# A 16-head self-attention taken two batches at a time, with query and key projections in split precision

### What does this kernel compute?

```python
for i in range(2):                      # tokens s:e = 0:128, 128:256
    h = einsum('od,bdl->bol', Wqkv[i], z1ss[:, :, s:e])
    h = h + einsum('od,bdl->bol', Winj[i], u1ss[:, :, s:e])
w_heads = concatenate(chunks, axis=2)   # [16, 3 * 1024, 256]
q, k, v = split(w_heads, 3, axis=1)
score = einsum('bndi,bndj->bnij', q + r_w_bias, k) / 8
prob = softmax(score, axis=-1)
attn_vec = einsum('bnij,bndj->bndi', prob, v)          # [16, 1024, 256]
x = einsum('od,bdl->bol', Wo, attn_vec) + bo + z1ss
m, var = mean(x, axis=1), var(x, axis=1)               # over 128 channels
return (x - m) * rsqrt(var + 1e-5)
```

### Which lines change?

- Two batches are worked on together: a slot is two heads of one batch, 16 slots a pair of batches. A projection of q or k makes 128 features for both batches (256 moving columns for each half of the tokens).
- The weights of q and k are split once, and the inputs once for a pair of batches, into high and low float32r halves, and each product of a q or k projection becomes three float32r products. v and the output product stay float32.
- q is projected three slots, k two slots ahead of the first scores that read them. q and k are kept for two groups of 128 features, not for all eight.
- The output product is done in four parts (slots 2, 3, 8, 9), for 512 columns; the layer norm follows in slots 10 to 12.
- At the layer's start, eight pieces of the weights (128x1024 each) get their high half by ScalarE and their low half by VectorE (four) and GpSimd (four).
- The next layer's weights go where the split weights' originals were; its MLP's weights are loaded one layer later.

```diff
-    J_GROUPS = [("q", 0), ("k", 0), ("q", 1), ("v", 0, 0), ("k", 1), ("v", 1, 0), ("q", 2), ("k", 2), ("v", 0, 1), ("q", 3), ("v", 1, 1), ("k", 3)]
-    EARLY = {6: 0, 7: 1}
-    FIRST = {0: 2, 1: 4, 2: 6, 3: 7, 4: 9, 5: 11}
-    SECOND = {0: 3, 1: 5, 3: 8, 4: 10}
-    TAIL_SLOT = {2: WO, 3: MEAN, 4: VAR, 5: BCAST}
+    H, D, L, B2 = 16, 64, 256, 2
+    NB2 = NB // B2
+    SLOTS, NN = M * B2, H * B2
+    FIRST = {}
+    for t in range(M):
+        FIRST[(2 * t - 3) % SLOTS], FIRST[(2 * t - 2) % SLOTS] = ("q", t), ("k", t)
+    EARLY = SLOTS - 3
+    V_SLOTS = [14, 15, 0, 1, 4, 5, 6, 7]
+    WO_SLOTS = [2, 3, 8, 9]
+    TAIL_SLOT = {9: WO, 10: MEAN, 11: VAR, 12: BCAST}
+    PIECES, BY_DVE = M, 4
...
             def project(b, kind):
...
-                    for mm in range(2):
-                        f0 = (0 if kind[0] == "q" else H * D) + (2 * kind[1] + mm) * P
-                        for s in range(2):
-                            o = bank[:, mm * L + s * P:mm * L + (s + 1) * P]
-                            pe.matmul(o, w["wq"][s][:, f0:f0 + P], z[:, p, s * P:(s + 1) * P], start=True, stop=False)
-                            last = pe.matmul(o, w["wi"][s][:, f0:f0 + P], u[:, p, s * P:(s + 1) * P], start=False, stop=True)
+                    for s in range(2):
+                        o = bank[:, s * L:(s + 1) * L]
+                        for n, (m_hi, m_lo) in enumerate(((z_hi, z_lo), (u_hi, u_lo))):
+                            s_hi, s_lo = (tile[:, 2 * s + n, f0:f0 + P] for tile in (w_hi, w_lo))
+                            m_hi, m_lo = (tile[:, p, s].rearrange("p b t -> p (b t)") for tile in (m_hi, m_lo))
+                            pe.matmul(o, s_hi, m_hi, start=(n == 0), stop=False)
+                            pe.matmul(o, s_hi, m_lo, start=False, stop=False)
+                            last = pe.matmul(o, s_lo, m_hi, start=False, stop=(n == 1))
...
+            def output(b, part):
+                if part == 0:
+                    pe.wait_ge(l_used, per_batch(b, NL, WO + 1))
+                    pe.wait_ge(c_used, per_batch(b, M, M + 1))
+                for t in range(2 * part, 2 * part + 2):
+                    last = pe.matmul(LB[:], w["wo"][:, t, :], attT[:, t, :], start=(t == 0), stop=(t == M - 1))
...
# ScalarE, before and after the slots of the first step
+                if b is None and new is not None:
+                    high_of_weights(0)
+                    high_of_inputs(new)
+                    high_of_weights(1)
...
+                    if b is not None and new is not None and slot == 9:
+                        high_of_inputs(new)
+                if b is None and new is not None:
+                    for n in range(2, PIECES):
+                        high_of_weights(n)
```

More of the change, by code:

```diff
@@ L848, in sem @@
             return sems.new("l1_" + name)
[L850 to L854, removed]
+        w_hi, w_lo = (sb(n, [P, 4, 2 * H * D], F32R) for n in ("w_hi", "w_lo"))
+        z, u = (sb(n, [P, 2, 2, B2, P]) for n in ("z", "u"))
+        z_hi, z_lo, u_hi, u_lo = (sb(n, [P, 2, 2, B2, P], F32R) for n in ("z_hi", "z_lo", "u_hi", "u_lo"))
+        attT = w["spare"].rearrange("p (m l) -> p m l", m=M)
+        q_full = sb("q_full", [P, 2, B2, P])
+        v = sb("v", [P, B2, 2, H * D])
+        q_hi, q_lo, k_hi, k_lo = (sb(n, [P, 2, 2, B2, P], F32R) for n in ("q_hi", "q_lo", "k_hi", "k_lo"))
         bias8 = sb("bias8", [P, M])
         prob, probT = sb("prob", [P, 4, 2, L]), sb("probT", [P, 2, 2, L])
[L857 to L859 removed]
+        negmax, rowsum, rinv = (sb(n, [P, NN, 2]) for n in ("negmax", "rowsum", "rinv"))
+        x1, xc, sq, out = (sb(n, [P, B2 * L]) for n in ("x1", "xc", "sq", "out"))
+        var, rstd, diag = sb("var", [P, 4]), sb("rstd", [P, 4]), sb("diag", [P, 4, P])
         J = [st.enter_context(nc.psum_tensor(f"l1_J{i}", [P, 512], F32)) for i in range(2)]
@@ L892, in load @@
                     sp.wait_ge(x1_ready, per_batch(last_use, 1, 1))
-                sp.dma_start(z[:, parity(b), :], src[index(b)]).then_inc(zu_loaded[parity(b)], 16)
-                sp.dma_start(u[:, parity(b), :], ctx_in[index(b)]).then_inc(zu_loaded[parity(b)], 16)
+                for to, ap in ((z, src), (u, ctx_in)):
+                    for bb in range(B2):
+                        sp.dma_start(to[:, parity(b), :, bb, :], of_pair(ap, b)[bb].rearrange("p (s t) -> p s t", s=2)).then_inc(zu_loaded[parity(b)], 16)
             def store(b):
                 sp.wait_ge(out_ready, per_batch(b, 1, 1))
-                sp.dma_start(dst[index(b)], out[:]).then_inc(stored, 16)
+                for bb in range(B2):
+                    sp.dma_start(of_pair(dst, b)[bb], out[:, bb * L:(bb + 1) * L]).then_inc(stored, 16)
             load(0, None)
             load(1, None)
-            with sp.Fori(0, NB // 2 - 1) as reg:
+            with sp.Fori(0, NB2 // 2 - 1) as reg:
                 for half in range(2):
@@ L934, in project @@
-                last.then_inc(j_ready, 1)
[L936 to L941, removed]
+                    _, bb, s, c = kind
+                    cols = slice(c * 512, (c + 1) * 512)
+                    pe.matmul(bank[:], z[:, p, s, bb, :], w["v"][:, 2 * s, cols], start=True, stop=False)
@@ new lines, in project @@
+                    last = pe.matmul(bank[:], u[:, p, s, bb, :], w["v"][:, 2 * s + 1, cols], start=False, stop=True)
+                else:
+                    t = kind[1]
+                    if isinstance(b, int) and b == 0:
+                        split_weights(2 * (t // 2) + (kind[0] == "k"))
+                    f0 = (H * D if kind[0] == "k" else 0) + t * P
+                    for s in range(2):
[6 more added lines that the diff above has]
+                            last = pe.matmul(o, s_lo, m_hi, start=False, stop=(n == 1))
@@ L942, in scores @@
+                last.then_inc(j_ready, 1)
+            def scores(b, slot):
+                t, bb = slot // B2, slot % B2
+                if bb == 0:
+                    pe.wait_ge(q_lo_ready, per_batch(b, M, t + 1))
+                    pe.wait_ge(k_ready, per_batch(b, M, t + 1))
+                pe.wait_ge(exp_done, per_batch(b, NN, 2 * slot + 2))
                 for it in range(2):
-                    tokens = slice(it * P, (it + 1) * P)
                     for term, (qs, ks) in enumerate(((q_hi, k_hi), (q_hi, k_lo), (q_lo, k_hi))):
@@ L946, in scores, with transposes @@
                             rows = slice(D * i, D * i + D)
-                            last = pe.matmul(S[i][:, it, :], qs[rows, p, tokens], ks[rows, p, :], start=(term == 0), stop=(term == 2))
+                            last = pe.matmul(S[i][:, it, :], qs[rows, t % 2, it, bb, :], ks[rows, t % 2, :, bb, :], start=(term == 0), stop=(term == 2))
                             if it == 1 and term == 2:
                                 last.then_inc(scores_ready, 1)
-            def transposes(b, p):
+            def transposes(b, slot):
                 for i in range(2):
-                    n = 2 * p + i
-                    pe.wait_ge(prob_ready, per_batch(b, H, n + 1))
-                    pe.wait_ge(probT_ready[i], per_batch(b, SLOTS, p + 1))
+                    n = 2 * slot + i
+                    pe.wait_ge(prob_ready, per_batch(b, NN, n + 1))
+                    pe.wait_ge(probT_ready[i], per_batch(b, SLOTS, slot + 1))
                     for jt in range(2):
@@ L959, in transposes, with attend @@
                     last.then_inc(t_ready, 1)
[L961 to L966, removed]
+            def attend(b, slot):
+                t, bb = slot // B2, slot % B2
+                if t % 4 == 0:
+                    pe.wait_ge(v_ready, per_batch(b, 8, 4 * (t // 4) + 2 * bb + 2))
+                if bb == 0:
+                    pe.wait_ge(c_used, per_batch(b, M, t + 1))
@@ L973, in attend @@
                 last.then_inc(pv_done, 1)
+            def output(b, part):
[4 more added lines that the diff above has]
+                    last = pe.matmul(LB[:], w["wo"][:, t, :], attT[:, t, :], start=(t == 0), stop=(t == M - 1))
+                if part == len(WO_SLOTS) - 1:
+                    last.then_inc(l_ready, 1)
@@ L975, in into_l @@
             def into_l(b, g):
                 pe.wait_ge(l_used, per_batch(b, NL, g + 1))
[L977 to L982, removed]
+                if g == MEAN:
+                    last = pe.matmul(LB[:], ones[:], x1[:], start=True, stop=True)
@@ L983, in into_l @@
                 elif g == VAR:
                     pe.wait_ge(sq_ready, per_batch(b, 1, 1))
-                    for c in range(2):
+                    for c in range(4):
                         last = pe.matmul(LB[:, c:c + 1], sq[:, c * P:(c + 1) * P], ones[:, 0:1], start=True, stop=True)
@@ L993, in step @@
             def step(old, b, new):
-                for p in range(SLOTS):
+                for slot in range(SLOTS):
+                    which = new if early(slot) else b
                     if b is not None:
[L996 to L1003, removed]
```

(162 more changed lines are left out.)

190 lines of the change are left out of this document (93 added, 97 removed).

### What does the profiler show before the change?

One profiled execution on the slowest core, in us unless ns is written; L12 is line 12 of the kernel. 1 busy time (PEld: TensorE's weight loads), 2 busy tenths in 40 slices (PEclk: granted clock), 3 DMA queues, 4 the chain that ended last, 5 costly groups with the idle time before them and its releaser, 6 DMA issues. The chain is left out here.

```text
span 2976.9 us, 52186 instructions
## 1 busy us (share of the span) xinstructions
PE 2682.2 (90%) x18488; PEld 2227.6 (75%) x18488; DVE 1609.7 (54%) x3218; ACT 1329.6 (45%) x4012; POOL 939.9 (32%) x902
## 2 busy tenths in 40 slices
PE   5777766999999999997999788999999999999969
PEld 3655655777777777765777677898998899999858
DVE  4889885454544545444666445544445544444444
ACT  1222221555555555553655434444444444444434
POOL 2334332444444444343455202221212322121110
PEclk9889886999999999998999898999999999999989
DMA  5121121000000000001000123000000000000021
GB/s 199 52 70 43 50 71 43 22 8 7 9 6 9 8 9 8 9 5 38 28 28 30 49 69 101 15 22 8 29 8 22 14 17 22 8 15 1 15 80 49
DMA packets 67530, 96.49 MB, mean 32 GB/s; under 512 B 8976, under 2 KB 52768, under 8 KB 66208
## 3 DMA queue, kind: packets, MB, share of 16 engines
q1 hardware_dynamic: 66032, 84.40, 9.4%
q0 software_dynamic: 1328, 9.96, 0.9%
HBM read 79.67 MB, written 14.68 MB: 32 GB/s over the span
## 5 line engine op out<-in xcount | busy, mean ns | idle before, releaser
L1121 POOL TENSOR_TENSOR l_prob<-l_prob,l_rinv 128x512 f32<-128x512 f32 x256 | 263.8, 1042 | 456.1 <-DVE l_rinv L1054 456.1
L1174 ACT ACTIVATE l_prob<-l_S,l_negmax 128x256 f32<-128x256 f32 x512 | 236.0, 473 | 126.9 <-DVE l_negmax L1050 123.1
L2389 ACT ACTIVATE l_k<-l_J,columns 128x512 f32<-128x512 f32 x128 | 88.1, 688 | 355.7 <-PE l_J L1990 355.5
L2256 DVE TENSOR_TENSOR l_att_lo<-l_C,l_att_hi 128x512 fp32r<-128x512 f32 x128 | 88.6, 692 | 261.4 <-ACT l_att_hi L2410 261.4
L2403 ACT ACTIVATE l_prob<-l_S,l_negmax 128x129 f32<-128x129 f32 x512 | 181.6, 368 | 88.9 <-DVE l_negmax L2241 81.3
L932 PE MATMUL l_J<-l_z,region 128*128 128x128 f32 x1024 | 212.7, 290 | 8.0 <-DMA l_u<-ctx_dram 8.0
L2328 POOL TENSOR_TENSOR l_learned<-l_prob,l_rinv 128x4 f32<-128x4 f32 x128 | 26.3, 205 | 613.0 <-DVE l_rinv L2252 610.5
L1060 DVE COPY l_probT<-l_T 128x512 f32<-128x512 f32 x128 | 88.6, 692 | 214.1 <-PE l_C L972 206.7
L933 PE MATMUL l_J<-l_u,region 128*128 128x128 f32 x1024 | 199.5, 277 | 0.0
L2236 DVE TENSOR_SCALAR l_q<-l_J,l_bqs 128x512 f32<-128x512 f32 x128 | 95.7, 748 | 164.2 <-PE l_J L1990 164.2
L1478 POOL TENSOR_TENSOR l_prob<-l_prob,l_rinv 128x512 f32<-128x512 f32 x128 | 133.1, 1041 | 162.4 <-DVE l_rinv L1434 160.3
(11 more groups left out here) (310 smaller groups left out, 7702.9 us busy)
## 6 DMA issues: line engine op xcount, KB each, us to landing
region<-v_dram SPq DMA_DIRECT2D x32, 512.0 KB, 4.9
hidden<-l_out SPq DMA_DIRECT2D x32, 128.0 KB, 1.7
region<-l_wq_dram POOLq DMA_DIRECT2D x2, 1536.0 KB, 10.9
region<-l_wi_dram POOLq DMA_DIRECT2D x2, 1536.0 KB, 14.1
l_x<-x_dram SPq DMA_DIRECT2D x8, 256.0 KB
v_dram<-l_v SPq DMA_DIRECT2D x16, 128.0 KB, 1.9
l_x_again<-x_dram SPq DMA_DIRECT2D x8, 256.0 KB
hidden<-l_out SPq DMA_DIRECT2D x8, 256.0 KB, 5.6
```

What stands on the lines that cost most here:

```text
L1121: pool.tensor_tensor(pr, pr, rinv[:, n, :].unsqueeze(2).broadcast_to([P, 2, L]), ALU.mult).then_inc(prob_ready, 1)
L1174: last = act.activation(prob[:, n % 4, it, :], S[n % 2][:, it, :], ACT.Exp, bias=negmax[:, n, it:it + 1], accum_out=rowsum[:, n, it:it + 1])
```

### How long did it take before?

| what | value |
|---|---|
| median of 3 runs | 2978.64 us (2974.67 to 2978.75) |
| profiled execution, own time | 2978.72 us |
| its span | 2976.9 us |
| busy over the whole span | PE 2682.2 us, DVE 1609.7, ACT 1329.6, POOL 939.9 |
| this layer: first to last row maximum (L1050) | 524.1 to 1330.7 us |
| in the layer, 1020 to 1100 us: PE, DVE, ACT, POOL busy | 78.34, 38.31, 45.04, 35.82 us of 80; granted clock 1.00 |
| start of the layer: first projection (L932) | 515.06 us, after 7.98 us of idle PE that a load ended |

### What happened to the run time?

The edit cost 0.77% of the run time.

The changed kernel took 3000.07 us (median of 4 runs, 2997.04 to 3002.62) beside 2976.74 us (median of 4 runs, 2974.67 to 2978.75) for the kernel before on the same chip: a ratio of 1.0077, 95% interval 1.0061 to 1.0093. It is slower by about 23 us, where 44 us less were forecast.

The account below looks back on a forecast made before the run. TensorE was taken to bound the layer; 47 us from split projections plus 20 from the wait for k, minus 23 of added costs, gave 44 us less: 2934 us, range 2908 to 2962.

Parts of the forecast that it names:

- an estimated 1 us a pair, 8 us: Input splits in slots 9 and 10, where VectorE also has the norm: 1 us a pair, 8 us added.
- The strongest way to slower: Shifted evacuations lengthen the softmax chain 1.3 us in each of 128 slots; time near 3027 us; chance of slower 0.05.
- TensorE bounds the layer: In the layer TensorE is busy 78.34 of 80 us, so work removed comes off almost one for one.
- The split projections save 47 us: Each of 128 q or k projections falls from 1.89 to 1.52 us, saving 47 us.
- The wait for k goes away, 20 us: TensorE's waits for k's low half, 20 us over the layer, nearly all vanish by projecting two and three slots ahead.
- The start, 11 us: At the layer's start, splitting delays the first projection 3 us; high and low halves on ScalarE and GpSimd add 8 us.
- The end, 4 us: The layer's drain now has the output product and norm of two batches, adding 4 us.

Follow-up runs that it names:

- the fastest full version: Changed kernel with the inputs' high halves moved to slot 11 and low halves right after slot 12's two maxima, nothing left out: 2955.07 us.

### Why was the prediction wrong?

**The main cause.** The kernel was 23 us slower, and not 44 us faster, above all because of a load that could not be issued in time. The changed kernel splits the next pair's inputs on ScalarE in slot 9, while the same slot's residual sum must first release the buffer that these inputs are loaded into. The load is issued at 792.79 us, ScalarE idles 5.47 us for it, the exponentials wait behind, TensorE idles 4.35 us and then runs at half its clock. Three slots take 25 us instead of 18, in each of six pairs. With nothing changed but the places of the splits (the high halves two slots later, the low halves in a gap of VectorE two slots later) the kernel took 2955.07 us in place of 3000.07, and was 0.79% faster than before. With the splits left in place but the residual, and so the load's wait, taken out, it took 2964.83 us. So about 35 of the 45 us are the late load, and by subtraction about 10 the place of the splits beside the layer norm.

**The step that failed.** The prediction took the splitting of the inputs as work: "an estimated 1 us a pair, 8 us", for VectorE with its layer norm in slots 9 and 10. It priced the operations and not what they wait for. As work the price was about right: with the load's wait taken out, the three slots were 1.2 us longer than without a split. But what this term stood for cost 45 us, and nothing where the splits had a free place (17.95 us for the three slots, against 17.93 in the last pair, which has no split). The rows to see it were there in part: the order in the diff, with the sum that frees the buffer in slot 9 and the split in slot 9, and the kernel before, in which the same load had from slot 2 to slot 6 to land. The strongest way to slower was told as a longer chain of exponentials in each of 128 slots; the exponentials did hold TensorE up, but for over 4 us in one slot of each of six pairs, by a load, and nowhere else for more than 1.3 us.

**TensorE bounds the layer: right.** With the float32 products put back into the q and k projections, most slots grew by 0.30 us and the kernel by 29 us. That an engine is busy 98% of the time says that its work is worth removing; it does not say that new waits on the other engines will be hidden.

**The split projections save 47 us: right in kind, too large.** A projection went from 1.89 to 1.53 us as forecast. But measured alone, with float32 products over the same 256 columns, the difference is 0.30 us a slot, 38 us for 128 of them, and 29 us in the time. A slot with a v projection went from 6.49 to 6.14 us, 0.35 us, of which some is then the pairing of the batches and not the split.

**The wait for k goes away, 20 us: right, but half was given back.** The wait of 16.4 us in 660 us, for the low half of k, is not seen after. The layer norm of 512 columns put in a new one: TensorE waits 10.0 us in the layer for the diagonal of inverse deviations, up to 2.4 us at a time.

**The start, 11 us: too small.** The first projection came 4.1 us later (3 forecast), the first scores 6.3 us later. The weight pieces cost more than the 8 us given to them: with six of eight pieces not split, the first pair's slots 0 and 1 were 12.6 us shorter, and the time 10.9 us.

**The end, 4 us: too small.** From the last scores to the next layer's first matmul it is 40.56 us after (1340.76 to 1381.32) against 29.50 us before (1329.12 to 1358.62), 11 us more where 4 were forecast. The step from the output product to the next one, the mean, grew by 5.5 us, the rest of the norm by 2.1, and the stretch from its last product to the next layer by 3.2. The output product of two batches took 8.78 us, against 3.69 us for one batch. Most of that is its doubled columns: eight products of 512 columns, at the 0.86 us from start to start that two of them show elsewhere in the layer (527.64 and 528.50), make an estimated 6.9 us. The rest is the lower clock that it began at, as the windows show (granted clock last but two):

```profile
1350.60:1354.00 3.40, 3.35 (x4) 1.51 (x5) 0.00 (x0) 0.00 (x0) 0.00 (x0) 0.50 0.00 0
1354.00:1359.50 5.50, 5.42 (x13) 2.09 (x11) 0.04 (x1) 0.00 (x0) 0.00 (x0) 1.00 0.00 0
```

The rows of the changed kernel's end:

```profile
1348.78 1.08 PE L1014 MATMUL l_C<-l_probT,l_v 128*64 128x256 f32 x8 [1.22 <-DVE l_probT L1110]
1350.65 8.78 PE L1022 MATMUL l_L<-region 128*128 128x512 f32 x16 [0.79 <-ACT region L1264]
1360.39 1.13 PE L1029 MATMUL l_L<-l_x,mean_of 128*128 128x512 f32 x2 [0.97 <-DVE l_x L1117]
1363.11 1.02 PE L1033 MATMUL l_L<-mean_of,l_sq 128*128 128x1 f32 x8 [1.59 <-ACT l_sq L1292]
1366.53 2.04 PE L1037 MATMUL l_L<-l_diag,full 128*128 128x128 f32 x8 [2.40 <-DVE l_diag L1132]
```

The sum closes roughly. Less: 38 us by the split products and 19 us by the wait for k. More: 45 us by the input splits, about 17 us at the start (6.3 + 10.9), 11 us at the end, 10 us in the layer norm. That makes 26 us more, where 23 were measured. That it closes so well is partly luck: with the 29 us that the split products showed in the time it would be 35 us more, the start and the norm's wait overlap other terms, and the end and the norm were read from traces and not tried alone. With the input splits put right the kernel gained 23 us on the one before, still only half of the 44 forecast; the start, the end and the norm's wait, 17, 11 and 10 us where 11, 4 and nothing were forecast, account for the rest within the roughness of these terms.

### What carries over to other kernels?

When work is put ahead in an engine's fixed order, look up what it waits for and when that can have been issued: two operations of 0.6 us in front of the exponentials that TensorE waited for made ScalarE wait 5.5 us and TensorE 4.35 us here, and the lower clock came with the pause. A buffer's last reader decides when the next load can begin, so put the first use of the loaded data several slots behind it. The Trainium skill, "DMA: Bandwidth & Descriptors", section "Rules for kernel authors", says to issue a transfer early and to wait on its semaphore late; the trace agrees, with 4.8 us from the first issue (792.79) to ScalarE's start (797.58), for which neither engine waited once the split stood two slots later. Where work is made larger per step (two batches for one), also count its first and last step, where nothing covers it.

### What did the runs show of the hardware?

- One pause of 4.35 us in an otherwise dense stream was enough to bring TensorE to its lower clock: products then started 0.21 us apart instead of 0.12, and slot 11 took 6.8 to 9.6 us where the last pair's took 5.67. The pauses of about 1 us before each group of heads in the kernel before had left the granted clock at 1.00.
- Pauses in between went either way. With the residual left out, TensorE waited 2.4 us for the layer norm once in each of six pairs; after one of these waits (ended 798.23 us) the granted clock was 0.52 over 798 to 800 us and slots 10 to 12 took 20.7 us, after the other five the norm's products ran at full speed (1.13 us for the group instead of 2.05) and the slots took 19.1.
- The low clock did not last equally long after like pauses of 4.3 us: it ended after some 3.5 us in one pair (at 804.5 us) and was still 0.50 after 9 us in another (pause ended 1009.6, 0.50 over 1018 to 1019 us).
- A float32 projection of the same work took 1.83 us as four products of 256 columns and 1.89 us as eight of 128.
- The changed kernel moved 2.08 MB on the first instruction queue, against 1.46 MB. In the layer some slots beside the loop's turn stay 1 to 2 us longer than their like (8.06 and 7.67 us where 6.15 is usual), in the fastest full version too (7.53 and 7.12). Whether that is the fetching of instructions was not tried.
